# Phase B of a graph network's layer: one quad of tiles a loop turn, rings of three, gathered rows scaled into a buffer of their own

**Trace summary.** One profiled execution on the slowest core, in us unless ns is written; L12 is line 12 of the kernel. 1 busy time (PEld: TensorE's weight loads), 2 busy tenths in 40 slices (PEclk: granted clock), 3 DMA queues, 4 the chain that ended last, 5 costly groups with the idle time before them and its releaser, 6 DMA issues.

```text
span 12927.2 us, 193732 instructions
## 1 busy us (share of the span) xinstructions
PE 6594.6 (51%) x45495; PEld 5699.7 (44%) x45814; DVE 6367.1 (49%) x24008; ACT 2914.8 (23%) x7919; POOL 6021.9 (47%) x6324
## 2 busy tenths in 40 slices
PE   3244444444577764444444377775444444447776
PEld 1143333333466553333333355654333333346655
DVE  8844444444455554444444455554444444445556
ACT  0011110111344441111111144442111111124444
POOL 0056666666322336666666532224666666643232
PEclk6555555555677875555555577786555555557787
DMA  0022222222422232222222422222222222242222
GB/s 16 16 57 57 57 58 57 58 57 57 72 73 70 72 68 58 57 57 57 57 58 57 64 72 69 73 71 63 58 57 58 57 58 57 57 68 72 71 72 66
DMA packets 921875, 778.07 MB, mean 60 GB/s; under 512 B 697300, under 2 KB 700660, under 8 KB 921460
## 3 DMA queue, kind: packets, MB, share of 16 engines
q0 software_dynamic: 199680, 368.45, 12.5%
q1 hardware_dynamic: 722164, 409.31, 11.6%
HBM read 620.19 MB, written 157.08 MB: 60 GB/s over the span
## 4 chain that ended last, share of the span: by engine, by line
another core or an unknown queue 39%; DVE 32%; issue 13%; PE 12%; DVEq 3%; ACT 1%; DMA 1%; POOL 0%; ACTq 0%; SPq 0%; POOLq 0%
DVE onehot L875 6%; PE bank L453 5%; DVE hidden L894 3%; DVE p_all L944 3%; DVE small L897 3%; PE bank L554 3%; DVE hidden L892 3%; PE bank L559 2%; DVE acc L783 2%; DVE acc L784 2%; DVE mask L907 1%; DVE mask L909 1%; DVE small L902 1%; DVE small L904 1%
## 5 line engine op out<-in xcount | busy, mean ns | idle before, releaser
L525 PE MATMUL bank<-p_all,onehot_t 128*128 x10032 | 2301.9, 424 | 2681.5 <-ACT onehot_t L634 1780.0
L525 PEld LDWEIGHTS bank<-p_all,onehot_t 128*128 128x128 f32 x10032 | 2187.2, 330 | 2740.2 <-issue 2740.2
L426 POOL DMA_INDIRECT got<-qx_table,index x2496 | 2422.8, 971 | 1572.0 <-ACT index L649 818.3
L440 POOL DMA_INDIRECT got<-y_table,index x1248 | 1186.7, 951 | 2841.5 <-PE bank L453 2317.1
L634 ACT CAST onehot_t<-bank 128x1024 f32<-128x1024 bf16 x630 | 637.6, 1012 | 5983.9 <-remote 5609.8
L875 DVE TENSOR_SCALAR onehot<-iota_b,rows_now 128x128 bf16<-128x128 bf16 x5040 | 912.3, 281 | 2108.6 <-remote 2072.4
L944 DVE SCALAR_TENSOR_TENSOR p_all<-iota_b,col_hi,bank 128x104 f32<-128x104 bf16 x3768 | 961.2, 317 | 1786.6 <-remote 1408.1
L426 POOL DMA_INDIRECT k_hot<-qx_table,index x1248 | 1180.4, 946 | 1131.2 <-ACT index L649 798.1
L453 PE MATMUL bank<-mask,onehot 128*128 128x3 bf16 x4992 | 516.7, 175 | 1963.3 <-issue 1945.7
L426 POOL DMA_INDIRECT g_hot<-qx_table,index x1248 | 1181.2, 946 | 392.7 <-issue 381.8
L453 PEld LDWEIGHTS bank<-mask,onehot 128*128 128x128 bf16 x4992 | 418.8, 113 | 2089.6 <-issue 2062.9
(11 more groups left out here) (158 smaller groups left out, 9179.9 us busy)
## 6 DMA issues: line engine op xcount, KB each, us to landing
p_all<-col_rows SPq DMA_DIRECT2D x474, 256.0 KB
kept_x<-got SPq DMA_DIRECT2D x312, 256.0 KB
k_x<-kept_x SPq DMA_DIRECT2D x312, 256.0 KB
got<-qx_table,index POOLq DMA_INDIRECT x2496
kept_x<-g_hot SPq DMA_DIRECT2D x156, 256.0 KB
p_all<-kept_x SPq DMA_DIRECT2D x156, 256.0 KB
g_hot<-qx_table,index POOLq DMA_INDIRECT x1248
k_hot<-qx_table,index POOLq DMA_INDIRECT x1248
```

The lines of the kernel that those rows point to most:

```text
L426: pool.indirect_dma_start(got[j][:, k, :], None, qx_table, bass.IndirectOffsetOnAxis(ap=index[j][:, k:k + 1], axis=0)).then_inc(a_got[j], 16)
L440: pool.indirect_dma_start(got[j][:, k, 0:HID], None, y_table, bass.IndirectOffsetOnAxis(ap=index[j][:, k:k + 1], axis=0)).then_inc(g_got[j ...
L525: last = mm(bank_p[h][:, k, :], onehot_t[h][:, k, :], p_all[:, ds(ids[k], 1), :].rearrange("p o d -> p (o d)"), start=True, stop=True)
```

**Starting point.**

| what | value |
|---|---|
| time, median of 3 runs | 12,935.65 us (12,914.15 to 12,937.99) |
| the profiled execution's own time | 12,929.04 us, span 12,927.2 us |
| PE (TensorE matmul) busy | 6,594.6 us, 51% |
| DVE (VectorE) busy | 6,367.1 us, 49% |
| POOL (GpSimd) busy | 6,021.9 us, 47% |
| ACT (ScalarE) busy | 2,914.8 us, 23% |
| granted TensorE clock, mean | 0.605 of full speed |
| chain that ended last | another core or an unknown queue 39%, DVE 32%, issue 13%, PE 12% |
| POOL gathers L440 got<-y_table | 1,248, eight for each of the 156 quads of phase B in three layers |

**Computes.**

```python
for l in range(3):
    f1 = relu(x[row] @ nb_W[l] + nb_b[l])
    f2 = relu(x[col] @ self_W[l] + self_b[l])
    h = relu(concatenate([f1, f2], axis=1) @ att1_W[l] + att1_b[l])
    log_alpha = (h @ att2_W[l] + att2_b[l])[:, 0]
    mask = clip(sigmoid(log_alpha) * 1.5 - 0.45, 0.0, 1.0)
    rowsum = segment_sum(mask, row, num_segments=n) + 1e-06
    d = clip(rowsum ** (-0.5), 0.0, 10.0)
    x = segment_sum((mask * d[row] * d[col])[:, None] * x[col], row, num_segments=n)
    out = out + x
return layernorm(x_in + out)
```

**Change tried.** Five things change in phase B, in TensorE's, VectorE's, ScalarE's and GpSimd's programs together. TensorE's loop takes one quad a turn (it took two), while the other engines' loops still take two. The one-hots of the rows (k_hot), the banks of the sums and the one-hots of the look-ups (look_t) are rings of three instead of two; the look-ups' banks are three halves instead of four. ScalarE scales the gathered rows into a buffer of its own (g_x), so GpSimd no longer waits for TensorE's sum (g_o) ahead of a gather. TensorE reads the offsets of two steps, 16 registers, with one load, two loads a quad, each ahead of the pick_rows before its use; before it was one load of eight registers right ahead of each sum. stay_busy writes bank 7 instead of bank 0.

```diff
-        onehot = [sb(f"onehot{h}", [PARTS, U, PARTS], BF16) for h in range(4)]
+        onehots = sb("onehots", [PARTS, 4 * U, PARTS], BF16)
+        onehot = [onehots[:, h * U:(h + 1) * U, :] for h in range(4)]
...
-        k_hot = [sb("k_hot0", [PARTS, U, PARTS], F32), in_p3([U, PARTS], F32)]
+        spare = onehots[:, :, :].rearrange("p k m -> p (k m)").bitcast(F32)
+        k_hot = [sb("k_hot0", [PARTS, U, PARTS], F32), in_p3([U, PARTS], F32),
+                 spare[:, 0:U * PARTS].rearrange("p (k m) -> p k m", m=PARTS)]
+        g_x = spare[:, U * PARTS:U * PARTS + U * HID].rearrange("p (k d) -> p k d", d=HID)
...
-        bank_d = [[bank[4 + 2 * j + q][:, :].rearrange("p (k m) -> p k m", k=U // 2) for q in range(2)]
-                  for j in range(2)]
+        bank_d = [bank[4 + c][:, :].rearrange("p (k m) -> p k m", k=U // 2) for c in range(3)]
...
                         pool.wait_ge(g_idx[j], l * (B_BODIES + 1) + b + 1)
-                        pool.wait_ge(g_o[j], l * B_BODIES + b)
...
+            spot = [[pe.alloc_register(f"pe_spot{h}_{k}") for k in range(2 * U)] for h in range(2)]
...
                 def pick_rows(b, i):
-                    j, k = i % 2, b * 6 + i
+                    k = b * 3 + i
                     pe.wait_ge(*turned(l, b, i))
                     for q in range(2):
-                        if not isinstance(k, int):
-                            pe.wait_ge(k_sel, l * (2 * (K_STEPS + 1)) + (k - 2) * 2 + (q + 1))
-                        for i in range(U // 2):
+                        n = 2 * i + q
+                        if not isinstance(k, int) or n >= 3:
+
+                            pe.wait_ge(k_sel, l * (2 * (K_STEPS + 1)) + b * 6 + (n - 2))
+                        for e in range(U // 2):
...
                 def stay_busy(n):
 
                     for _ in range(n):
-                        clear(bank[0])
-
-                def sum_edges(to, hot, rows, at, ready, half):
+                        clear(bank[7])
+
+                def spots(h, at):
+
+                    pe.load(spot[h], spot_of[0:1, ds(at, 2 * U)])
+
+                def sum_edges(to, j, hot, rows, ready, half):
+                    at = [pe.snap(r, min_val=0, max_val=(U - 1) * HID)
+                          for r in spot[j // 2][j % 2 * U:(j % 2 + 1) * U]]
                     for k in range(U):
...
-                with pe.Fori(0, B_BODIES) as b:
-                    for i in range(6):
-                        k = b * 6 + i
-                        at = spots(blk[0], look_step(b, i) * U)
-                        pe.wait_ge(*joined(l, b, i - 2))
-                        clear(bank[1 + i % 2])
+                clear(bank[2]).then_inc(k_o[2], 1)
+                spots(0, 0)
+                with pe.Fori(0, QUADS) as b:
+                    m = l * QUADS + b
+                    for i in range(3):
+                        k = b * 3 + i
+                        pe.wait_ge(*joined(l, b, i - 3))
+                        clear(bank[i])
                         stay_busy(2)
                         pe.wait_ge(k_w, l * (K_STEPS + 1) + k + 1)
-                        sum_edges(bank[1 + i % 2], k_hot[i % 2], k_x[i % 3], at, k_xs,
-                                  (l * K_STEPS + k) * 2).then_inc(k_o[i % 3], 1)
-                        if i % 3 == 1:
-                            m = l * QUADS + (b * 2 + i // 3)
-                            at = spots(blk[1], (b * 8 + (4 * (i // 3) + 3)) * U)
+                        sum_edges(bank[i], i, k_hot[i], k_x[i], k_xs, (l * K_STEPS + k) * 2).then_inc(k_o[i], 1)
+                        if i == 0:
+                            spots(1, (b * 4 + 2) * U)
+                        if i == 2:
+                            spots(0, (b * 4 + 4) * U)
                         pick_rows(b, i + 2)
-                        if i % 3 == 1:
+                        if i == 1:
                             pe.wait_ge(g_acc, m)
                             clear(bank[3])
                             stay_busy(1)
                             pe.wait_ge(g_w, m + 1)
-                            sum_edges(bank[3], g_hot, got[i // 3], at, g_xs, m * 2).then_inc(g_o[i // 3], 1)
+                            sum_edges(bank[3], 3, g_hot, g_x, g_xs, m * 2).then_inc(g_o, 1)
                         stay_busy(2)
...
                     if not isinstance(k, int):
-                        act.wait_ge(k_rows, l * (2 * (K_STEPS + 2)) + (k - 1) * 2)
+                        act.wait_ge(k_rows, l * (2 * (K_STEPS + 2)) + (k - 2) * 2)
...
                         act.wait_ge(g_got[j], (l * B_BODIES + b + 1) * GOT)
-                        scale_rows(got[j], lambda k: mask[:, ds((b * 8 + (4 * j + 3)) * U + k, 1)], g_xs)
+
+                        act.wait_ge(g_o, l * QUADS + (b * 2 + j))
+                        scale_rows(g_x, got[j], lambda k: mask[:, ds((b * 8 + (4 * j + 3)) * U + k, 1)], g_xs)
                         a.copy(index[j][:, :], col_id[:, ds((b * 8 + (4 * j + 11)) * U, U)]).then_inc(g_idx[j], 1)
...
                     if not isinstance(k, int):
-                        dve.wait_ge(k_rows, l * (2 * (K_STEPS + 2)) + (k - 1) * 2)
+                        dve.wait_ge(k_rows, l * (2 * (K_STEPS + 2)) + (k - 2) * 2)
...
                     dve.wait_ge(*joined(l, b, i - 2))
                     dve.wait_ge(*summed(l, b, i - 1))
-                    join(k_blk, bank[1 + (i - 1) % 2]).then_inc(k_acc[(i - 1) % 2], 1)
+                    dve.wait_ge(*joined(l, b * 2, i - 2))
+                    dve.wait_ge(*summed(l, b * 2, i - 1))
+                    join(k_blk, bank[(i - 1) % 3]).then_inc(k_acc[(i - 1) % 3], 1)
```

More of the change, by code:

```diff
@@ L164, in build @@
         block_of = sb("block_of", [1, TILES + AHEAD], mybir.dt.int16)
-        spot_of = sb("spot_of", [1, TILES], mybir.dt.int16)
+        spot_of = sb("spot_of", [1, TILES + 2 * U], mybir.dt.int16)
         words = p3.bitcast(I32)
@@ L199, in ring @@
             return [sb(f"{name}{h}", shape, dt) for h in range(2)]
-        onehot = [sb(f"onehot{h}", [PARTS, U, PARTS], BF16) for h in range(4)]
+        onehots = sb("onehots", [PARTS, 4 * U, PARTS], BF16)
+        onehot = [onehots[:, h * U:(h + 1) * U, :] for h in range(4)]
         onehot_t = ring("onehot_t", [PARTS, U, PARTS], F32)
-        look_t = [onehot_t[h][:, :, :].rearrange("p k m -> p (k m)").bitcast(BF16)[:, 0:U * PARTS]
-                  .rearrange("p (k m) -> p k m", m=PARTS) for h in range(2)]
+        look_t = [onehot_t[c % 2][:, :, :].rearrange("p k m -> p (k m)").bitcast(BF16)
+                  [:, c // 2 * U * PARTS:(c // 2 + 1) * U * PARTS]
+                  .rearrange("p (k m) -> p k m", m=PARTS) for c in range(3)]
         index = [sb(f"index{h}", [PARTS, U], I32) for h in range(4)]
@@ L266, in build @@
             sem("m_rows"), sem("m_ch"), sem("m_sqrt"), sem("m_d"), sem("m_y"), sem("m_yst"))
-        g_idx, g_got, g_w, g_o, g_acc = two("g_idx"), two("g_got"), sem("g_w"), two("g_o"), sem("g_acc")
+        g_idx, g_got, g_w, g_o, g_acc = two("g_idx"), two("g_got"), sem("g_w"), sem("g_o"), sem("g_acc")
         k_colin, k_xin, k_o = ([sem(f"{name}{c}") for c in range(3)] for name in ("k_colin", "k_xin", "k_o"))
@@ L272, in build @@
             sem("k_rows"), sem("k_sel"), sem("k_wt"), sem("k_w"), sem("k_xs"), sem("g_xs"),
-            two("k_acc"))
+            [sem(f"k_acc{c}") for c in range(3)])
         l_end = sem("l_end")
@@ L284, in piece, with nth, summed, joined @@
             return slice(c * (NB // PIECES), (c + 1) * (NB // PIECES))
[L288 to L301, removed]
+        def nth(l, quad, i):
+            return l * (QUADS + (i % 3 == 2)) + (quad + (i // 3 + 1 + (i % 3 == 2)))
+        def summed(l, quad, i):
+            return k_o[i % 3], nth(l, quad, i)
+        def joined(l, quad, i):
+            return k_acc[i % 3], nth(l, quad, i)
+        def turned(l, quad, i):
+            if i % 3 == 0:
+                return k_onehot[0], l * (QUADS + 1) + (quad + (i // 3 + 1))
+            return k_onehot[1], l * (2 * QUADS + 1) + (quad * 2 + (2 * (i // 3) + i % 3))
         def columns_in(l, b, i):
@@ L383, in _ @@
                         load_columns((i + 2) % 3, look_step(b, i + 2) * U)
-                        sp.wait_ge(*summed(l, b, i - 3))
+                        sp.wait_ge(*summed(l, b * 2, i - 3))
                         sp.sem_inc(sp_go, 1)
@@ L546, in pick_rows @@
                 def pick_rows(b, i):
-                    j, k = i % 2, b * 6 + i
+                    k = b * 3 + i
                     pe.wait_ge(*turned(l, b, i))
                     for q in range(2):
-                        if not isinstance(k, int):
-                            pe.wait_ge(k_sel, l * (2 * (K_STEPS + 1)) + (k - 2) * 2 + (q + 1))
-                        for i in range(U // 2):
+                        n = 2 * i + q
+                        if not isinstance(k, int) or n >= 3:
+                            pe.wait_ge(k_sel, l * (2 * (K_STEPS + 1)) + b * 6 + (n - 2))
```

(78 more changed lines are left out.)

**Estimate beforehand.** In phase B TensorE (24.4 of 25.2 us a quad) and VectorE were taken as about equally full; gains of 1.8 and 0.4 us, 2.2 a quad, times 156 make 343 us, giving 12,590 us, 8 in 10 between 12,280 and 12,900.

**Effect.** Slower: a run takes 1.1% more time than it did.

The changed kernel takes 13,066.1 us (median of 6 runs, 13,041.0 to 13,100.6) against 12,934.5 us (6 runs): a ratio of 1.0107, 95% interval 1.0089 to 1.0124. It is slower by about 1%, where faster was forecast. Beside the kernel before on another chip the ratio was 1.0186 (1.0159 to 1.0212). The chips differ (the kernel before took 12,693 to 12,934 us on them, as medians), so all that follows compares ratios to the kernel before on the same chip.

A forecast was written before the change was run, and what follows sets the result against it.

The forecast's parts named there:

- The change halves the loads, about 3 us of TensorE's quad go: Phase B, TensorE: with half as many register loads, each well ahead of its use, about 3 us a quad go.
- 5.9 us a quad: Phase B, TensorE: time in front of L559 and L554 with only issue to wait for, read mostly as four register loads.
- Each load well ahead of its use: Phase B, TensorE: loads placed well before their use, part of the claim that about 3 us a quad go.
- The forecast's main term: Phase B, VectorE: its 1.8 us a quad of waiting for TensorE's look-ups was counted as gained.
- The earlier gather moves off the end of VectorE's loop body; most of the unnamed 9.4 us stays: Phase B: gather starts 6.8 us earlier but is no shorter; most of VectorE's 9.4 us wait without named releaser stays.
- the 0.4 us a quad of the forecast: Phase B, VectorE: the gain expected from its wait without a named releaser, 0.4 us a quad.
- The rings of three let TensorE and the gather run on: Phase B: rings of three and the scaled rows' own buffer let both run on; VectorE's 1.8 us wait should shrink.
- The way to the slower side: Phase B: if standstills are instruction supply held up by the gather, 1 us a quad is added, 13,090 us; slower 0.16.
- the 1 us a quad: Phase B, slower case: added as the earlier gather meets both loops and three half banks, TensorE's loop turning twice as often.
- the turns: Phase B, slower case: TensorE turns its loop twice as often, one reason for the 1 us a quad added.
- the three half banks: Phase B, slower case: the earlier gather meets the look-ups' three half banks, one reason for the 1 us a quad added.

**Why the prediction was wrong.**

**The cause of the measured outcome.** The forecast was a gain, to 12,590 us; measured were 13,066 us, a loss of 1.1%, most of it in phase B, the part of a layer that the change rewrites (156 quads of 32 tiles). Two parts of the change that each make the kernel faster make it slower together. With the long register loads (two of 16 registers a quad for four of 8) as the only change the kernel before ran at 0.977 of its time, with the early gather as the only change at 0.990, with both in the whole change at 1.011 and 1.019 on two chips; taking either of the two out of the changed kernel brought 0.991 (short loads) or 0.977 (GpSimd waits for TensorE's sum again).

TensorE stands still in two places. One is its loads. The other is the gather: in the later part of its ten microseconds TensorE starts one or two matmuls each 0.7 to 1.4 us with no wait pending; with the gathers left out these standstills were gone and the changed kernel ran at 0.947. Where the long loads meet a gather that waits for TensorE's sum, 838 to 863 of 1,194 us of loads fall inside a gather, and TensorE idles about 4 us a quad in loads and 0.5 us near the gather. In the changed kernel only 36 to 52 us of the loads fall inside a gather: it idles 2.6 to 2.9 us in loads and another 3.4 to 3.6 us near the gather. (With the early gather and short loads it is 1.6 to 1.9 and 3.6 us.)

A large part of the loss is the clock. From the kernel before to the changed kernel a quad grew from 25.8 to 26.6 us, and of that some 0.3 us are idle time and 0.5 us longer busy time (19.4 to 19.9 us, matmuls and weight loads). In the changed kernel 13.1 to 13.5 us of a quad run at the lower of TensorE's two levels, 1.2 GHz, against 7.2 to 7.7 us in the kernels with one of the two parts, and its busy time of 19.9 us a quad stands against 17.7 to 18.7 us. The lower clock goes with more idle time; that the idle time lowers it is argued, and no run shows it by itself.

That the loss needs both parts is shown by the runs. That the overlap of loads and gathers is the reason is what the traces of eight kernels agree on, and what single gathers of the changed kernel show as well (1.35 us of idle time outside loads at the 13 that hold a whole load, 3.8 us at the 142 that hold none); no run moved a load alone into or out of a gather, and none told a load's length from its place (before, three of the four loads stood right ahead of a sum, the fourth ahead of look-ups).

**"The change halves the loads, about 3 us of TensorE's quad go."** This step failed first, in its reading and in its price. The prediction read most of 5.9 us a quad, in which TensorE waited for nothing that the profile names, as the four register loads, and took half of it away. In the trace of the kernel before only 2.0 us a quad of TensorE's idle time lie in the loads and 3.2 us near the gather. The 5.9 us are also waits of the weight loads, added to the busy time of the matmuls; the matmuls' own waits at the same two lines, the look-ups and the extra matmuls on zeros, are 4.4 us a quad (kernel before, 3700 to 4600 us):

```profile
PE bank L554 <- issue: 98.0, 85, 2.0
...
PE bank L559 <- issue: 57.8, 71, 1.6
```

And halving the number of loads does not halve their cost, as a load costs by the register: 1.92 us for 8, 3.79 us for 16, some 0.24 us each; all loads took 1,199 us before and 1,194 us after. The Trainium skill (Runtime: NRT & Kernel Launch, Instruction fetch mechanics) puts the register loads that the runtime injects at about 200 ns a register, even in bulk. The trace agrees in kind for this kernel's own loads, with 240 ns.

**"Each load well ahead of its use."** It is ahead, but a load holds up TensorE's instructions wherever it stands: behind 311 of the changed kernel's 315 loads the next work is a look-up (a one-hot matmul whose result VectorE selects from), and it starts some 0.3 us after the load has ended. So the place decides only what a load delays and what it overlaps. Here it delays the look-ups that VectorE waits for: that wait grew from 65 to 160 us in 900 us, from 1.9 to 4.7 us a quad (111 us in 900 with the short loads put back). The forecast's main term, 1.8 of its 2.2 us a quad, was that this wait goes.

**"The earlier gather moves off the end of VectorE's loop body; most of the unnamed 9.4 us stays."** VectorE's wait without a named releaser did shrink, from 337 to 250 us in 900 us, and by more than the 0.4 us a quad of the forecast: by some 2.3 us (9.7 to 7.4). The growth of the wait for look-ups outweighs it. And the prediction took the standstill for VectorE's. It is TensorE's as well, and since the chain in the changed kernel is TensorE's alone, VectorE's gain paid nothing.

**"The rings of three let TensorE and the gather run on."** Worth nothing that counts: with short loads and the gather's wait put back, rings, own buffer and one quad a turn together gave 0.9985 (0.9971 to 1.0000).

**The way to the slower side.** The prediction named a slower outcome, 13,090 us, if the gather holds up the engines' instructions. That idea fits the run without gathers. That its time came near the measured 13,066 us is luck, as its reasons for the 1 us a quad did not hold. The early gather alone made the kernel before faster (0.990). With two quads a turn in TensorE's loop the changed kernel stayed at 1.016, so the turns cost nothing. Nor did the three half banks bind: no wait for VectorE stands in the changed kernel's chain between 3700 and 4600 us. The Trainium skill (Runtime: NRT & Kernel Launch, Instruction fetch mechanics) says that a taken branch to a target outside the instruction window forces a fetch by DMA; by such a fetch twice the turns could cost. The page of the profile shows 24 and 6 packets of the two instruction queues in the whole run, for 156 turns of this loop alone, so the trace shows no such fetch at a turn.

**What to carry to other kernels.**

Before fewer, larger register loads are counted as a gain, read one load's duration: here it grew in step with the registers, and what regrouping gained or lost went with what the loads then overlapped. Two standstills of one engine that fall together cost once; a wait taken away from another engine can pull them apart, so each part of a rebuild is worth a run alone and with its neighbours. When one part makes the chain belong to a single engine, count that engine's idle time and granted clock, not the waits that the others lost.

**What the runs showed of the hardware that was not expected.**

GpSimd's eight indirect gathers, 10 us in all, hold up other engines: TensorE got one or two matmuls each 0.7 to 1.4 us in the middle of a sum with no wait pending, and VectorE stood up to 10.7 us in the kernel before. Without gathers TensorE's idle time near them (3.4 to 3.6 us a quad) and VectorE's unnamed waits were gone. Why the gather does it is open; that it is the supply of instructions is argued, and the instruction queues moved no packet between 3,474 and 4,746 us of the changed kernel, in which the standstills came all the same.

The standstill does not start with the gather. In the changed kernel the first idle stretch of 0.3 us or more outside loads and waits comes 4.7 us after the gather's first issue (median), when TensorE has run some 112 instructions since that issue. With short loads, part of which lie inside the gather, it comes after 7.5 to 8.1 us and 124 to 145 instructions. With long loads inside the gather 149 and 152 of 156 gathers have none. It is as if TensorE had a stock of instructions to live on and a load inside the gather saved some of it, which would explain why a load of 3.79 us leaves only 0.5 us of the standstill. But the kernel without any loads got 7.8 us and 162 instructions far, so the stock would not be of one size; no run tested this, and it stays open.
